# The routed experts of a gated transformer block: tiles of 256 rows with staged stationary weights

### Which function is being tuned?

```python
def _ffn(x, w1, w2, w3):
    return silu(x @ w1.T) * (x @ w3.T) @ w2.T          # 128 -> 256 -> 128
h = layernorm(x) * (1 + cb) + sb
shared = sum(_ffn(h, sw1[i], sw2[i], sw3[i]) for i in range(2))
rw, sel = top_k(h @ router_w.T + expert_bias, 2)       # 8 experts
rw = softmax(rw)
out = sum over the two chosen e of rw[e] * _ffn(h, w1[e], w2[e], w3[e]) + shared
x = x + gb * out
```

### What does the change do?

A tile has 256 rows (`TR`), as two sub-tiles of 128, so there are 40 tiles in 5 turns of eight slots. The first products are turned round: a 128 x 128 piece of the expert's weights is stationary and the 256 transposed rows are moving, so each tile has 12 products of 256 columns, and G comes out transposed; `G_T` and `take_GT` are gone. The stationary weights are no longer addressed in place: SyncE copies the expert's high and low `w13` (128 x 512 each) from SBUF to one of two staging pairs in SBUF for each tile. TensorE loads the expert's number once in each `second`. The scatter of a tile is two indirect DMAs, and `y_sb` has a ring of four. The table of tiles is worked out with 256 in place of 128, and filler rows grow likewise.

```diff
@@ -76,9 +76,13 @@
 RSQRT_STEPS = 9
-U = 12
-RING = 4
-AHEAD, BEHIND_T, BEHIND_D = 2, 2, 3
+SUB = 2
+TR = SUB * P
+U = 8
+RING = 8
+YRING = 4
+PAIR = 2
+AHEAD, BEHIND = 2, 1
@@ -243,14 +248,17 @@
                       for a in (upd, qS))
...
         tile_row = sb("tile_row", [1, NTILE], I32)
-        tile_expert = sb("tile_expert", [1, NTILE + BEHIND_D], I32)
-
-
-        rows, y_sb, t_silu = (a.rearrange("p (u n) -> p u n", n=n) for a, n in zip(
-            parts(S[:, :, :].rearrange("p v n -> p (v n)"), U * ROW, U * P, 2 * HID), (ROW, P, HID)))
-        t_G = upd[:, 0:2, :].rearrange("p a (r n) -> p (a r) n", n=HID)
-        t_GT = qS[:, :, :].rearrange("p a (r n) -> p (a r) n", n=HID)
-        t_hi, t_lo = (a[:, :].rearrange("p (r n) -> p r n", n=P) for a in (vT_hi, vT_lo))
+        tile_expert = sb("tile_expert", [1, NTILE], I32)
+
+
+        rows, y_sb = parts(S[:, :, :].rearrange("p v n -> p (v n)")[:, 0:RING * SUB * ROW + YRING * SUB * P],
+                           RING * SUB * ROW, YRING * SUB * P)
+        rows = rows.rearrange("p (u s w) -> p u s w", s=SUB, w=ROW)
+        y_sb = y_sb.rearrange("p (u s n) -> p u s n", s=SUB, n=P)
+        t_silu = qS
+        t_G = upd[:, 0:PAIR, :]
+        st_hi, st_lo = (hT_hi, h2T_hi), (hT_lo, h2T_lo)
+        t_hi, t_lo = (a[:, :].rearrange("p (r n) -> p r n", n=TR) for a in (vT_hi, vT_lo))
@@ -422,26 +429,34 @@
             sp.dma_start(w13, w13T).then_inc(ld["w13"], 16)
...
-            sp.dma_start(h_dram[NEXP * REG:, :].rearrange("(n p) w -> n p w", p=P),
+            sp.dma_start(h_dram[NEXP * REG:, :].rearrange("(n p) w -> n p w", p=TR),
                          pads[NEXP:, :, :]).then_inc(s_pad, 16)
...
                 r = sp.value_load(pad_row[0:1, e:e + 1], min_val=e * REG, max_val=e * REG + NTOK)
-                sp.dma_start(h_dram[bass.ds(r, P), :], pads[e, :, :]).then_inc(s_pad, 16)
+                sp.dma_start(h_dram[bass.ds(r, TR), :], pads[e, :, :]).then_inc(s_pad, 16)
             sp.wait_ge(s_table, 1)
             sp.wait_ge(s_pad, 16 * (NEXP + 1))
+            sp.wait_ge(s_f1, NF1 * NB)
             sp.wait_ge(s_scatter, 16 * 2 * NT * NB)
...
                 for u in range(U):
-                    r = sp.value_load(tile_row[0:1, bass.ds(q * U + u, 1)], min_val=0, max_val=h_dram.shape[0] - P)
-                    wait(sp, s_yrow[u], 16 * q)
-                    sp.dma_start(rows[:, u, :], h_dram[bass.ds(r, P), :]).then_inc(s_trow[u], 16)
+                    r = sp.value_load(tile_row[0:1, bass.ds(q * U + u, 1)], min_val=0, max_val=h_dram.shape[0] - TR)
+                    wait(sp, s_yrow[u % RING], 16 * SUB * (LAPS * q + u // RING))
+                    sp.dma_start(rows[:, u % RING, :, :], h_dram[bass.ds(r, TR), :].rearrange("(s p) w -> p s w", p=P)) \
+                        .then_inc(s_trow[u % RING], 16)
+                    e = sp.value_load(tile_expert[0:1, bass.ds(q * U + u, 1)], min_val=0, max_val=NEXP - 1)
+                    wait(sp, s_tf1, 2 * (q * U + u - 1))
+                    for whole, stage in ((w13_hi, st_hi), (w13_lo, st_lo)):
+                        sp.dma_start(stage[u % PAIR][:, :].bitcast(F32),
+                                     whole[:, NSH:, :].rearrange("p e n -> p (e n)")[:, bass.ds(e * 2 * HID, 2 * HID)].bitcast(F32)) \
+                            .then_inc(s_stage[u % PAIR], 16)
             turns(sp, body)
-            for u in range(U):
-                sp.wait_ge(s_yrow[u], 16 * TURNS)
+            for u in range(RING):
+                sp.wait_ge(s_yrow[u], 16 * SUB * LAPS * TURNS)
@@ -737,62 +752,54 @@
...
             pe.wait_ge(s_table, 1)
-            w_hi = w13_hi[:, NSH:, :].rearrange("p e n -> p (e n)")
-            w_lo = w13_lo[:, NSH:, :].rearrange("p e n -> p (e n)")
             w_2 = w2_sb[:, NSH:, :, :].rearrange("p e c n -> p (e c n)")
-            experts = []
...
                 j = q * U + u
-                wait(pe, s_trow[u], 16 * q + 16)
+                wait(pe, s_trow[u % RING], 16 * (LAPS * q + u // RING) + 16)
                 wait(pe, s_thi, j - 1)
                 wait(pe, s_tlo, j - 1)
-                pe.transpose(at[u % 2][:, 0:P], rows[:, u, 0:P], ident[:, :]).then_inc(s_tr, 1)
+                for k in range(SUB):
+                    ins = pe.transpose(at[u % 2][:, k * P:(k + 1) * P], rows[:, u % RING, k, 0:P], ident[:, :])
+                ins.then_inc(s_tr, 1)
...
                 j = q * U + u
-                e = experts[BEHIND_D + u]
+                wait(pe, s_stage[u % PAIR], 32 * (U // PAIR * q + u // PAIR + 1))
                 wait(pe, s_thi, j + 1)
...
                 wait(pe, s_tG, j - 1)
-                w = bass.ds(e * 2 * HID, 2 * HID)
-                pe.matmul(ff[u % 2][:, :], t_lo[:, u % RING, :], w_hi[:, w], start=True, stop=False)
-                pe.matmul(ff[u % 2][:, :], t_hi[:, u % RING, :], w_hi[:, w], start=False, stop=False)
-                pe.matmul(ff[u % 2][:, :], t_hi[:, u % RING, :], w_lo[:, w], start=False, stop=True).then_inc(s_tf1, 1)
-
-            def G_T(q, u):
+                hi, lo = t_hi[:, u % PAIR, :], t_lo[:, u % PAIR, :]
+                for k in range(2):
+                    for c in range(NC):
+                        dst = ff[2 * (u % 2) + k][:, c * TR:(c + 1) * TR]
+                        w = slice(k * HID + c * P, k * HID + (c + 1) * P)
+                        pe.matmul(dst, st_hi[u % PAIR][:, w], hi, start=True, stop=False)
+                        pe.matmul(dst, st_hi[u % PAIR][:, w], lo, start=False, stop=False)
+                        ins = pe.matmul(dst, st_lo[u % PAIR][:, w], hi, start=False, stop=True)
+                    ins.then_inc(s_tf1, 1)
+
+            def second(q, u):
                 j = q * U + u
+                e = nc.values_load_multi_w_load_instructions(
+                    tile_expert[0:1, bass.ds(j, 1)], engines=(mybir.EngineType.PE,), min_val=0, max_val=NEXP - 1,
+                    skip_runtime_bounds_check_because="the table holds minima with NEXP - 1")[1][0]
+                bank = (ybank, obank)[u % 2]
                 wait(pe, s_tG, j + 1)
-                wait(pe, s_tGT, j - 1)
-                for c in range(NC):
-                    ins = pe.transpose(ff[2 + u % 2][:, c * P:(c + 1) * P], t_G[:, u % RING, c * P:(c + 1) * P], ident[:, :])
-                ins.then_inc(s_tGt, 1)
-
-            def second(q, u, column=None):
-                j = q * U + u
-                e = experts[BEHIND_D + u - (0 if column is None else column)]
-                bank = (ybank, obank)[u % 2]
-                wait(pe, s_tGT, j + 1)
                 wait(pe, s_ty, j - 1)
-                for c in range(NC):
-                    ins = pe.matmul(bank[:, 0:P], t_GT[:, u % RING, c * P:(c + 1) * P],
-                                    w_2[:, bass.ds(e * HID + c * P, P)], start=(c == 0), stop=(c == NC - 1))
+                for k in range(SUB):
+                    for c in range(NC):
+                        ins = pe.matmul(bank[:, k * P:(k + 1) * P], t_G[:, u % PAIR, c * TR + k * P:c * TR + (k + 1) * P],
+                                        w_2[:, bass.ds(e * HID + c * P, P)], start=(c == 0), stop=(c == NC - 1))
                 ins.then_inc(s_tf2, 1)
             def body(q, start, end):
-                experts[:] = nc.values_load_multi_w_load_instructions(
-                    tile_expert[0:1, bass.ds(q * U, U + BEHIND_D)], engines=(mybir.EngineType.PE,), min_val=0,
-                    max_val=NEXP - 1, skip_runtime_bounds_check_because="the table holds minima with NEXP - 1")[1]
                 for u in range(U):
...
                     step(rows_T, q, u, AHEAD, start, end)
-                    step(G_T, q, u, -BEHIND_T, start, end)
-                    step(lambda q, s: second(q, s, U if s > u else 0), q, u, -BEHIND_D, start, end)
+                    step(second, q, u, -BEHIND, start, end)
                 if end:
-                    for n in range(BEHIND_D):
-                        if n >= BEHIND_D - BEHIND_T:
-                            G_T(q, U - BEHIND_D + n)
-                        second(q, U - BEHIND_D + n)
+                    second(q, U - BEHIND)
@@ -939,29 +946,29 @@
             def hi(q, u):
...
                 wait(act, s_tr, j + 1)
-                wait(act, s_tf1, j - RING + 1)
-                act.activation(t_hi[:, u % RING, :], at[u % 2][:, 0:P], ACT.Copy).then_inc(s_thi, 1)
+                wait(act, s_tf1, 2 * (j - 1))
+                act.activation(t_hi[:, u % PAIR, :], at[u % 2][:, 0:TR], ACT.Copy).then_inc(s_thi, 1)
...
                 j = q * U + u
-                wait(act, s_tf1, j + 1)
+                wait(act, s_tf1, 2 * j + 1)
                 wait(act, s_tG, j - 1)
-                act.activation(t_silu[:, u % 2, :], ff[u % 2][:, 0:HID], ACT.Silu).then_inc(s_tsilu, 1)
+                act.activation(t_silu[:, u % PAIR, :], ff[2 * (u % 2)][:, :], ACT.Silu).then_inc(s_tsilu, 1)
...
                 wait(act, s_tf2, j + 1)
```

(76 more changed lines are left out.)

### What does the profiler show before the change?

How to read it: one execution, slowest core, us unless ns; L and a number is a source line. 1 busy time by engine, 2 the same in 40 slices (tenths; PEclk the granted TensorE clock), 3 DMA queues, 4 the chain that set the end, 5 groups by cost and what they waited for, 6 DMA issues and landing times.

```text
span 570.5 us, 9102 instructions
## 1 busy us (share of the span) xinstructions
PE 425.9 (75%) x2018; PEld 311.4 (55%) x2019; DVE 410.8 (72%) x1112; ACT 202.7 (36%) x507; POOL 317.3 (56%) x350
## 2 busy tenths in 40 slices
PE   4657768967967968977977987894789899999300
PEld 4522544744644655655655574483567787788200
DVE  4899978778788787788688778845345565556185
ACT  3641341441441342252252141021144555455170
POOL 0227554555655664674564466464447776777553
PEclk9958768978988988987997897896889999999855
DMA  9600000100000000000000010010322322232393
GB/s 263 272 1 0 1 0 0 34 6 0 25 14 0 19 19 0 13 24 0 5 32 0 0 37 1 0 39 0 84 64 83 91 81 74 83 84 70 90 293 91
DMA packets 32955, 28.44 MB, mean 50 GB/s; under 512 B 4362, under 2 KB 29970, under 8 KB 32658
## 3 DMA queue, kind: packets, MB, share of 16 engines
q1 hardware_dynamic: 28578, 19.20, 12.0%
q0 software_dynamic: 4352, 8.95, 4.7%
HBM read 17.10 MB, written 12.10 MB: 51 GB/s over the span
## 4 chain that ended last, share of the span: by engine, by line
PE 44%; DVE 40%; issue 8%; ACT 2%; DMA 2%; POOL 1%; DVEq 1%; SPq 1%; POOLq 0%; ACTq 0%
DVE S L1296 8%; PE at L586 5%; PE obank L599 4%; PE ff L759 3%; PE ff L760 3%; PE ff L761 3%; PE obank L778 3%; PE at L587 3%; PE ff L768 3%; PE ybank L778 2%; DVE at L1288 2%; DVE S L1451 2%; DVE tmp L74 2%; PE ff L462 2%; DVE earlier L1248 2%
## 5 line engine op out<-in xcount | busy, mean ns | idle before, releaser
L1012 POOL TENSOR_TENSOR qS<-S,qT 128x512 f32<-128x512 f32 x56 | 71.3, 1285 | 68.0 <-PE obank L599 63.2
L586 PE MATMUL at<-vT_hi,spread_v 128*128 128x512 f32 x64 | 47.2, 738 | 61.1 <-DVE S L1296 44.7
L1296 DVE TENSOR_TENSOR_SCAN S<-decay,S,at 128x512 f32<-128x512 f32 x64 | 80.1, 1271 | 1.0
L1071 POOL DMA_INDIRECT y_dram<-S x72 | 70.8, 984 | 15.6 <-POOL carrier L1070 8.6
L1040 POOL DMA_INDIRECT h_dram<-h,target_i x64 | 61.9, 968 | 21.1 <-issue 20.5
L599 PE MATMUL obank<-qS,gather_v 128*128 128x512 f32 x112 | 65.4, 692 | 1.5 <-ACT hT L819 0.9
L586 PEld LDWEIGHTS at<-vT_hi,spread_v 128*128 128x128 f32 x64 | 15.8, 247 | 88.9 <-DVE S L1296 67.8
L1431 DVE COPY qS<-ff 128x256 f32<-128x256 f32 x72 | 30.6, 425 | 46.6 <-PE ff L768 46.1
L876 ACT ACTIVATE work<-ff 128x512 f32<-128x512 f32 x32 | 19.1, 597 | 117.2 <-PE ff L464 117.2
L1288 DVE TENSOR_TENSOR at<-at,khat 128x512 f32<-128x512 f32 x64 | 44.2, 692 | 6.9 <-PE at L587 4.4
L1205 DVE TENSOR_TENSOR work<-ff,work 128x512 f32<-128x512 f32 x32 | 21.8, 683 | 30.1 <-ACT work L876 29.9
(11 more groups left out here) (209 smaller groups left out, 1052.3 us busy)
## 6 DMA issues: line engine op xcount, KB each, us to landing
S<-h_dram SPq DMA_DIRECT2D x72, 64.5 KB, 1.8
work<-in_w13T SPq DMA_DIRECT2D x1, 2560.0 KB, 9.4
xall<-in_x SPq DMA_DIRECT2D x8, 256.0 KB, 5.4
w_hi<-y_dram SPq DMA_DIRECT2D x8, 256.0 KB, 5.2
w_lo<-y_dram SPq DMA_DIRECT2D x8, 256.0 KB, 5.4
out<-work SPq DMA_DIRECT2D x8, 256.0 KB, 2.4
w_sb<-in_w2T SPq DMA_DIRECT2D x1, 1280.0 KB, 12.1
y_dram<-S POOLq DMA_INDIRECT x72, 2.3
```

The source lines that it names most:

```text
L586: pe.matmul(bank[:, :], spread_v[:, v, :], vT_hi[:, :], start=True, stop=False)
L1012: pool.tensor_tensor(qS[:, v % 2, :], S[:, v, :], qT[:, :], ALU.mult).then_inc(s_qS, 1)
L1071: pool.indirect_dma_start(out=y_dram[:, :], out_offset=bass.IndirectOffsetOnAxis(ap=rows[:, u, P:P + 1].bitcast(I32), axis=0), in_=y_sb[:, ...
L1296: dve.tensor_tensor_scan(S[:, v, :], decay[:, :], at[v % 2][:, :], S0[:, v:v + 1], ALU.mult, ALU.add) \
```

### What were the times without the change?

| | before |
|---|---|
| time, median of 3 runs | 572.37 us (568.1 to 573.72) |
| the profiled execution's own time | 572.34 us |
| its span in the profile | 570.5 us |
| mean granted TensorE clock over the span | 0.866 |
| PE busy | 425.9 us (75%) |
| VectorE busy | 410.8 us (72%) |
| GpSimd busy | 317.3 us (56%) |
| ScalarE busy | 202.7 us (36%) |
| 16 DMA engines, mean share and rate from 500 to 530 us | 0.26, 73 GB/s |
| PE busy from 500 to 530 us | 29.03 us of 30 |

### What did the forecast say?

The prediction took the wait for rows queued behind weight copies as the bound: 3.3 us a tile, 132 us for 40 tiles against 114 (+18), about +2 at the ends, less jitter: 589 us, range 567 to 612.

### What happened to the run time?

The edit cost 11.6% of the run time.

| | before | after |
|---|---|---|
| time, median | 571.05 us (568.1 to 574.81, 10 runs) | 639.54 us (631.83 to 645.68, 10 runs) |
| ratio after / before | | 1.1161, 95% interval 1.1111 to 1.1211 |
| span in the profile | 570.5 us | 636.5 us |
| stage of tiles, first transpose to last product, from the trace | 413.7 to 534 us: 120 us | 410.1 to 595.8 us: 186 us |
| granted clock, PE busy, DMA rate in that stage | 0.99, 110.7 us, 77 GB/s | 0.87, 133.7 us, 167 GB/s |

The kernel became 12% slower, and the 66 us between the spans are the 66 us between the stages. The turned-round tiles by themselves are a small gain; the weight copies, which SyncE has to issue in order with the rows, cost 77 us, as the experiments show.

What follows compares the result with a forecast made beforehand.

Steps and rivals of the forecast that it cites:

- TensorE alone would need 2.53 us a tile and gain a little: Stage of tiles: TensorE's work put at 2.53 to 2.67 us a tile, a gain of 1 to 7 us.
- The stage before had been put at 114 us: Stage of tiles before the change: 72 tiles at 1.47 us and five gaps of 1.51 us, 106 + 8.
- The rows of the next tile are issued behind copies that wait for an earlier tile, so every second tile stands still: DMA queue: copies wait for the first product two tiles back, rows follow; two tiles take 6.6 us, 3.3 each.
- The rows land 4.1 us after the first product's end: Wait for the next tile's rows: 1.9 + 1.8 + 0.4 us from the first product's end to landing.
- The rows' own part: Within the 4.1 us wait: 1.8 us for a small load to land after issue, plus 0.4.
- the term for the copies' transfer: Within the 4.1 us wait: 512 KB of weights take some 1.9 us, from a 2560 KB load's 9.4 us.
- Then TensorE needs its 2.5 us: After the rows land: TensorE works 2.5 us until the next first product ends, making 6.6 us for two tiles.
- its upper end, 610 us: Whole kernel: slower copies, or a clock that falls in the waits, would bring 610 us.
- The sum: Whole kernel: 589 us, range 567 to 612; slower by over 1% given 0.70.
- 18 for the stage: Stage of tiles: 40 tiles at 3.3 us take 132 us against 114, so +18.
- 2 for its ends: Ends of the stage: a start one copy later and two scatters in a row at the end, about +2 us.
- the 3 us taken off for jitter that waits absorb: Whole kernel: the forecast of 589 us was stated as without the jitter that waits absorb.

### Why was the prediction wrong?

The main cause of the outcome: each tile's weights are copied from SBUF to SBUF by DMAs that SyncE issues, in order with the rows and after a wait. Without these copies the kernel took 562.7 us, with them 639.5: they cost 77 us, against 9 us that the rest of the change gains (571 to 572 before). The rows stood behind the copies in SyncE's stream (37 us), and SyncE's own instructions for a tile took longer than TensorE's work (at least 28 us). The bytes themselves had a small part: with half of each copy the kernel was 9 us faster.

1. *TensorE alone would need 2.53 us a tile and gain a little.* Right: without the copies a tile took 2.52 us, and the kernel ran at 0.985 of the time before. Twelve products of 256 columns took 0.12 us each, with no gap between them for their weight loads. The stage before had been put at 114 us; by the trace it took 120, in part because the granted clock was 0.79 in its first 8 us. Not foreseen was that GpSimd, with two scatters a tile, needs 2.64 us.

2. *The rows of the next tile are issued behind copies that wait for an earlier tile, so every second tile stands still.* Right, and shown: with only the rows' issue moved two tiles earlier the kernel took 602.8 us, 37 less. Every second tile stood still, as described.

3. *The rows land 4.1 us after the first product's end: 1.9 for 512 KB, 1.8 latency, 0.4 for themselves.* The total was 4.8 us, so it looks nearly right, but that is luck. The rows' own part held: 2.40 us from issue to landing in the pair of tiles read from the trace, 2.2 predicted. But the term for the copies' transfer was wrong: the rows' median landing took 2.2 us after issue with and without copies in front, so the transfer added nothing to it. In its place stood 2.39 us of SyncE's own instructions: two issues of 0.51 and 0.53, a register load of 0.54, and address work. The sum had no term for the issuing engine.

4. *Then TensorE needs its 2.5 us.* This is the step that failed most: it needed 4.7 us (493.58 to 498.30). The 12 products took 2.60 us rather than 1.41, since the granted clock was 0.50 after the stand; before the second product TensorE stood 0.52 us, with the register load for the expert's number (0.58 us) begun only at 493.7, after the wait; the second product took 1.17 in place of 0.90, and the transposes 0.44 in place of 0.22. So this pair took 9.55 us and not 6.6, and 40 tiles 186 us and not 132. The clock is not the whole of it: it fell in 12 of the 19 pairs after the first, and a pair in which it stayed at full speed still took 8.24 us, of which 3.6 from the landing of the rows (502.95 to 506.54) and not 2.5. The prediction named a falling clock only as the way to its upper end, 610 us, and gave it no term, though it had itself computed stands in every pair. With products that nobody reads in the stand, the clock stayed at 1.00 and the kernel took 629.1 us, 10.5 less; by the starts of the products the low clock cost about 12 us.

5. *The sum.* Slower was right, and for the reason given; the size, forecast as 18 us more, was 68, above the range. The terms as written, 18 for the stage and 2 for its ends on 572, give 592; the 3 us taken off for jitter that waits absorb stood on no row.

Once the order is mended, what the copies still cost is SyncE again. With the rows issued two tiles earlier, SyncE took 3.52 us of its own instructions for a tile and set the pace. With the copies' addresses fixed besides (no expert's number to load) and every byte still copied, the kernel took 574.3 us. With the rows moved earlier and each copy halved it took 593.6. So of 77 us, 37 are the order of rows and copies, 28 more go with the load of the expert's number and the address made of it, and 12 remain with fixed addresses (562.7 against 574.3). What those 12 are made of was not tried, nor was issuing the rows or the copies from another engine's queue. The split is one path through the effects, since the clock, the order and the issue overlap.

### What carries over to other kernels?

When a change adds DMAs to an engine's stream, add up that engine's own instructions for one tile (register loads, address arithmetic, 0.4 to 0.6 us per issue) as for any compute engine, and put no load behind a wait that it does not need. If the sum shows TensorE standing idle in every period, as here some 2.4 us in 9.55, price what follows at the lower clock too, as the upper case. And when the wait list says "waits for DMA", read the chain before blaming bytes: here it led to SyncE's instructions, and copies of half the size took only 9 us away.

### What did the runs show of the hardware?

- One DMA issue held SyncE for 0.38 us (129 KB of rows), and mostly 0.48 to 0.61 us (256 KB from SBUF to SBUF, the longest 0.80); with 128 KB it was still 0.51 and 0.53. The Trainium skill, "DMA: Bandwidth & Descriptors", section "Issuing engines are not separate DMA queues", says that issuing from several engines saves only the sequencer's time, "which is usually small relative to the DMA itself". Here the two differ less than that suggests: 0.50 and 0.53 us of issue for copies that landed 2.4 and 2.6 us after (medians), and in a stream of them the issue time counted: three issues were 1.42 of the 3.52 us that SyncE needed for a tile.
- A register load from SBUF on SyncE took 269 ns in the kernel without copies, 278 just after two copies of 128 KB were issued, and 536 after two of 256 KB (medians of 40). That the copies' traffic delays it is inferred from these three.
- In the changed kernel TensorE stood idle for 1.4 to 2.6 us before each of the 12 even tiles whose products then ran at a granted clock of 0.50 (1.2 GHz), all or most of them; 7 others, after 0.3 to 2.8 us, ran at 1.00. With products that nobody reads in the stands it was 1.00 in each stretch of 20 us from 420 to 580 us. In the kernel with rows moved earlier, whose waits from 480 to 500 us were at most 1.1 us each, it stayed at 1.00 there (0.91 to 1.00 in other stretches of that stage).
